# Experts' top-128 search split into two passes, with the merge of the half lists done by bitonic stages in rows

**Profiler page.** How to read it: one execution, slowest core, us unless ns; L and a number is a source line. 1 busy time by engine, 2 the same in 40 slices (tenths; PEclk the granted TensorE clock), 3 DMA queues, 4 the chain that set the end, 5 groups by cost and what they waited for, 6 DMA issues and landing times.

```text
span 2398.4 us, 32202 instructions
## 1 busy us (share of the span) xinstructions
PE 1963.9 (82%) x11449; PEld 947.8 (40%) x11449; DVE 1678.0 (70%) x3478; ACT 1401.9 (58%) x1657; POOL 1153.0 (48%) x700
## 2 busy tenths in 40 slices
PE   7999999999999999640276389988989898989895
PEld 2334343434333434220154135554445454545452
DVE  4677777777777776539732347878878788877674
ACT  3886868686877787500133146665656565656662
POOL 0887878888787989800178212222212222222220
PEclk8999999999999999965589569998989899989996
DMA  4201001010101010130176289997979898989880
GB/s 104 81 20 32 21 20 33 20 33 20 34 19 33 20 29 20 27 84 0 24 152 135 33 278 334 318 326 244 329 244 324 251 325 259 318 260 300 272 264 9
DMA packets 157289, 338.80 MB, mean 141 GB/s; under 512 B 50470, under 2 KB 110156, under 8 KB 124364
## 3 DMA queue, kind: packets, MB, share of 16 engines
q1 hardware_dynamic: 130252, 195.97, 28.3%
q10 hardware_dynamic: 18432, 134.49, 16.2%
q0 software_dynamic: 8448, 6.30, 1.9%
HBM read 168.14 MB, written 150.21 MB: 133 GB/s over the span
## 4 chain that ended last, share of the span: by engine, by line
PE 40%; DVE 17%; POOL 17%; ACT 11%; issue 8%; DMA 5%; SPq 1%; ACTq 0%; DVEq 0%; POOLq 0%
POOL a_S L641 9%; PE ps L1366 6%; PE ps L1344 6%; POOL a_W L646 6%; PE ps L295 6%; PE ps L1382 4%; DMA shift_dram<-c_U 3%; DVE x L1626 3%; PE ps L251 3%; PE ps L313 3%; ACT c_EX L1456 3%; PE ps L335 3%; ACT a_S L571 2%; DVE x L1633 2%; DVE r_idx L763 2%
## 5 line engine op out<-in xcount | busy, mean ns | idle before, releaser
L641 POOL TENSOR_TENSOR a_S<-a_S 128x1024 f32<-128x1024 f32 x256 | 486.4, 1934 | 204.4 <-ACT a_S L576 204.4
L1271 POOL TENSOR_SCALAR x<-x,c_MX 128x512 f32<-128x512 f32 x128 | 200.4, 1565 | 794.0 <-DVE c_MX L1626 794.0
L421 DVE TENSOR_SCALAR a_S<-ps 128x1024 f32<-128x1024 f32 x256 | 301.3, 1219 | 175.9 <-PE ps L295 175.3
L1626 DVE CUSTOM_DVE_ANT_0 x<-ps,c_SK 128x512 f32<-128x512 f32 x512 | 332.9, 688 | 123.4 <-PE ps L1354 121.1
L1444 ACT ACTIVATE c_U<-ps 128x512 f32<-128x512 f32 x512 | 278.0, 596 | 217.6 <-PE ps L1344 177.4
L1456 ACT ACTIVATE c_EX<-ps,eps_cols 128x1024 f32<-128x1024 f32 x256 | 285.1, 1114 | 186.4 <-PE ps L1366 171.2
L1366 PE MATMUL ps<-ident,x 128*128 128x128 f32 x2048 | 291.2, 288 | 63.8 <-ACT c_EX L1456 32.7
L1344 PE MATMUL ps<-c_PM,c_QV 32*128 32x512 f32 x1024 | 327.6, 686 | 9.5 <-ACT c_U L1444 9.2
L1354 PE MATMUL ps<-c_KM,c_QU 32*128 32x512 f32 x1024 | 332.4, 666 | 0.0
L1366 PEld LDWEIGHTS ps<-ident,x 128*128 128x128 f32 x2048 | 241.5, 148 | 220.3 <-issue 173.8
L646 POOL TENSOR_TENSOR a_W<-a_S 128x1024 f32<-128x1024 f32 x128 | 307.5, 2437 | 0.0
(11 more groups left out here) (235 smaller groups left out, 2633.0 us busy)
## 6 DMA issues: line engine op xcount, KB each, us to landing
shift_dram<-c_U ACTq DMA_DIRECT2D x128, 1026.0 KB, 7.7
c_SK<-shift_dram SPq DMA_DIRECT2D x128, 1024.0 KB, 8.5
a_RR<-a_RC SPq DMA_DIRECT2D x256, 64.0 KB, 2.0
e_W<-in_L_ffn_W SPq DMA_DIRECT2D x48, 256.0 KB, 3.1
j_A<-acc_dram SPq DMA_DIRECT2D x32, 256.0 KB, 9.4
acc_dram<-zeros SPq DMA_DIRECT2D x24, 256.0 KB, 3.6
a_QR<-a_R SPq DMA_DIRECT2D x192, 4.0 KB
a_KR<-a_R SPq DMA_DIRECT2D x192, 4.0 KB
```

Source lines behind the costliest of these rows:

```text
L421: e.tensor_scalar(d.S[:, s, 2 * pr + odd, 2 * half:2 * half + 2, :], score_ps[odd][:, :, :], TINY, None, ALU.max).then_inc(d.clamped, 1)
L641: e.tensor_tensor(w, w, w, ALU.mult).then_inc(d.squared, 1)
L1626: e.tensor_tensor_reduce(c.TS[:, s, n, :], c.c_ps[n % 2], c.SK[:, w % NK, n, :], 1.0, -3.0e38, ALU.add, ALU.max, c.MX[:, s, n:n + 1]).then ...
```

**Starting point.**

| What | us |
|---|---|
| Time, median of 3 runs (lowest to highest) | 2408.18 (2407.49 to 2408.87) |
| The profiled execution's own time | 2400.2 |
| Its span | 2398.4 |
| PE busy in the span | 1963.9 (82%) |
| DVE busy | 1678.0 (70%) |
| ACT busy | 1401.9 (58%) |
| POOL busy | 1153.0 (48%) |

**Task.**

```python
x = _layernorm(x + _L0_attn_ref(x, ...))   # distance attention, 16 heads; x is (8, 512, 128)
# _L0_ffn_ref, 48 experts, each takes the best 128 of all 4096 tokens
logits = xf @ Wr.T                          # 4096 x 48
vals, idx = jax.lax.top_k(logits.T, cap)    # cap = 128
w = jax.nn.softmax(vals, axis=-1)
xg = xf[idx]
h = gelu(einsum('ecd,esdm->ecsm', xg, W1) + b1[:, None])
y = einsum('ecsm,esmk->ecsk', h, W2) + b2[:, None]
out = zeros_like(xf).at[idx.reshape(-1)].add(y.reshape(-1, D) * w)
x = _layernorm(x + out)
# then _L1_attn_ref and _L1_ffn_ref, with their layer norms
```

**Modification.** The logits of batches 0 to 6 are made inside the distance attention: x1 of a batch is turned, kept and multiplied by the router's weights two units after the batch's output projection, with 256 columns for each half of the batch. The x1 tile holds one batch in place of eight. The search has two passes: one over the 1280 columns of the first five batches, whose 47 instructions are put into DVE's stream in units 24 to 33 by a table (`EARLY`), and one over the 768 columns of the last three after the attention. Each pass has its lists numbered, merged across the two halves without a transpose, and sorted by 7 bitonic stages on 48 partitions; a last step merges the results of the passes. The router's weights are loaded at the start.

```diff
+def logits_batch(u):
+    return (u - 7) // NG + 1 if u >= 7 and (u - 7) % NG == 0 and (u - 7) // NG < B - 1 else 0
...
-            o = k.x1[:, b * NT:(b + 1) * NT, :]
             for dst in (k.x1_dram, k.acc_dram[0]):
-                e.dma_start(dst[b * T:(b + 1) * T, :].rearrange("(n p) d -> p n d", p=P), o).then_inc(k.x1_stored, 16)
+                e.dma_start(dst[b * T:(b + 1) * T, :].rearrange("(n p) d -> p n d", p=P), k.x1[:, :, :]
+                            ).then_inc(k.x1_stored, 16)
...
-    e.wait_ge(d.b_in, 16)
+    e.wait_ge(d.b_in, 32)
     e.wait_ge(k.constants, 1)
+    e.transpose(prj_ps[:, 0, 4 * H0:4 * H0 + EX], k.r.Wr, k.ident[0:EX, 0:EX])
     e.transpose(prj_ps[0:E0, 0, 0:4 * H0], d.brow[:, :], k.ident[0:4 * H0, 0:4 * H0]).then_inc(d.prj_made, 1)
...
+    def turn_x1(b):
+        bank = bank_of(("turn_x1", b))
+        e.wait_ge(k.x1_made, b + 1)
+        for n in range(NT):
+            t = e.transpose(bank[:, n * P:(n + 1) * P], k.x1[:, n, :], k.ident[:, :])
+        t.then_inc(d.prj_made, 1)
+    def logits(b):
+        bank = bank_of(("logits", b))
+        e.wait_ge(d.prj_read, PRJ["turn_x1", b] + 1)
+        for half in range(2):
+            t = e.matmul(bank[64 * half:64 * half + 64, 0:HB], k.r.WrT[:, :], k.r.x1T[:, half * HB:(half + 1) * HB],
+                         start=True, stop=True)
+        t.then_inc(d.prj_made, 1)
 
     def project_keys(u, pr):
...
+        if logits_batch(u):
+            turn_x1(logits_batch(u) - 1)
         if before:
             apply_pair(u - 1, 0)
...
         if now:
             project_values(u, 1)
+        if logits_batch(u):
+            logits(logits_batch(u) - 1)
         if before:
             apply_pair(u - 1, 1)
...
     def normalise_batch(b):
         e.wait_ge(d.rstd_made, 2 * b + 2)
+        if b:
+            e.wait_ge(d.prj_made, PRJ["turn_x1", b - 1] + 1)
+            e.wait_ge(k.x1_stored, 32 * b)
         for i in range(NT):
-            t = e.tensor_scalar(k.x1[:, b * NT + i, :], d.X[:, b % 3, i, :], d.ln.mv[:, i, 0:1],
+            t = e.tensor_scalar(k.x1[:, i, :], d.X[:, b % 3, i, :], d.ln.mv[:, i, 0:1],
                                 d.ln.rstd[:, i:i + 1], ALU.subtract, ALU.mult)
         t.then_inc(k.x1_made, 1)
...
+    def keep_x1(b):
+        bank = bank_of(("turn_x1", b))
+        if b:
+            e.wait_ge(d.prj_made, PRJ["logits", b - 1] + 1)
+        e.tensor_copy(k.r.x1T[:, :], bank).then_inc(d.prj_read, 1)
+    def keep_logits(b):
+        e.tensor_copy(logits_of(k.r, b), bank_of(("logits", b))[:, 0:HB]).then_inc(d.prj_read, 1)
...
             keep_gate(u - 1, 1)
+        early_picks(e, k, u, 0)
         if now:
             clamp(u, 1)
...
+        if logits_batch(u):
+            keep_x1(logits_batch(u) - 1)
         if before:
             gate(u - 1, 0)
         if after:
             rows_parts(u + 1)
+        early_picks(e, k, u, 1)
         if now:
             clamp(u, 2)
...
             keep_values(u, 0)
+            early_picks(e, k, u, 2)
             clamp(u, 3)
...
+        if logits_batch(u):
+            keep_logits(logits_batch(u) - 1)
         if b >= 0:
             normalise_batch(b)
+        early_picks(e, k, u, 3)
         if 2 <= u < UNITS + 2:
             divide(u - 2)
+        early_picks(e, k, u, 4)
         if before:
             gate(u - 1, 1)
...
 EX, NS, CAP = 48, 4, 128
-HALF = ROWS_ALL // 2
+HB = T // 2
 NB = 8
+FIRST_BATCHES = 5
+BATCHES = (FIRST_BATCHES, B - FIRST_BATCHES)
+ROUNDS = CAP // 8
+PICKS = 3 * ROUNDS - 1
+SORTS = CAP.bit_length() - 1
+MERGE_STEPS = 4
+NUMBERED = (BATCHES[0] + 1, BATCHES[1] + 1)
+LISTED = NUMBERED[0] + MERGE_STEPS + 3 * SORTS
...
+    r.L, r.x1T, lists = k.space[:, T:T + B * HB], k.space[:, T + B * HB:2 * T + B * HB], 2 * T + B * HB
+    r.vals, r.idxf, r.TV0, r.TV1, r.TI0, r.TI1, r.RV, r.RI = (k.space[:, lists + n * CAP:lists + (n + 1) * CAP]
+                                                              for n in range(8))
+    r.TV, r.TI = (r.TV0, r.TV1), (r.TI0, r.TI1)
+    r.ge, r.dif, r.Wr = r.x1T[:, 0:CAP], r.x1T[:, CAP:2 * CAP], r.RV[0:EX, :]
+    r.idx, r.WrT, r.off = k.zeros[:, :].bitcast(U32), sb("r_WrT", [P, 64]), sb("r_off", [P, 2])
...
+def pick(e, k, g, n):
+    r = k.r
+    first = FIRST_BATCHES * HB * g
+    L = r.L[:, first:first + BATCHES[g] * HB]
+    s = slice(8 * (n // 3), 8 * (n // 3) + 8)
+    if n:
+        e.wait_ge(r.picked, PICKS * g + n)
+    elif g == 0:
+        e.wait_ge(k.d.prj_read, PRJ["logits", FIRST_BATCHES - 1] + 1)
+        e.wait_ge(k.zeroed, 16 * (NACC - 1) * NTT // 4)
+    else:
+        e.wait_ge(k.d.prj_read, PRJ["logits", B - 2] + 1)
+        e.wait_ge(r.logits_kept, 1)
+        e.wait_ge(r.merged, LISTED)
+    if n % 3 == 0:
+        e.max(r.vals[:, s], L).then_inc(r.picked, 1)
+    elif n % 3 == 1:
+        e.max_index(r.idx[:, s], r.vals[:, s], L).then_inc(r.picked, 1)
+    else:
+        e.match_replace(L, r.vals[:, s], L, -3.0e38).then_inc(r.picked, 1)
...
+def number_tokens(e, k, g):
+    r, at = k.r, LISTED * g
+    e.wait_ge(r.picked, PICKS * (g + 1))
+    e.wait_ge(r.off_made, 2)
+    e.wait_ge(k.d.prj_made, PRJ["logits", B - 2] + 1)
+    if g:
+        e.wait_ge(r.logits_made, 1)
+    e.tensor_copy(r.idxf, r.idx).then_inc(r.merged, 1)
+    e.wait_ge(r.merged, at + 1)
+    before = r.off[:, g:g + 1].broadcast_to([P, CAP])
+    for b in range(1, BATCHES[g]):
+        e.scalar_tensor_tensor(r.dif[:, :], r.idxf, float(HB * b), before, ALU.is_ge, ALU.add).then_inc(r.merged, 1)
+        e.wait_ge(r.merged, at + 1 + b)
+        before = r.dif[:, :]
+    e.scalar_tensor_tensor(r.idxf, r.dif[:, :], float(HB), r.idxf, ALU.mult, ALU.add).then_inc(r.merged, 1)
+    e.tensor_copy(r.TV1[0:EX, :], r.vals[64:64 + EX, ::-1])
+    e.wait_ge(r.merged, at + 1 + BATCHES[g])
+    e.tensor_copy(r.TI1[0:EX, :], r.idxf[64:64 + EX, ::-1]).then_inc(r.merged, 1)
+def better(e, k, values, places, other_values, other_places, out_values, out_places, at):
+    r, x = k.r, slice(0, EX)
+    e.wait_ge(r.merged, at)
+    e.tensor_tensor(r.ge[x, :], values[x, :], other_values[x, :], ALU.is_ge)
+    e.tensor_tensor(r.dif[x, :], places[x, :], other_places[x, :], ALU.subtract).then_inc(r.merged, 1)
+    e.tensor_tensor(out_values[x, :], values[x, :], other_values[x, :], ALU.max)
+    e.wait_ge(r.merged, at + 1)
+    e.tensor_tensor(r.dif[x, :], r.dif[x, :], r.ge[x, :], ALU.mult).then_inc(r.merged, 1)
+    e.wait_ge(r.merged, at + 2)
+    e.tensor_tensor(out_places[x, :], r.dif[x, :], other_places[x, :], ALU.add).then_inc(r.merged, 1)
+def merge_lists(e, k, g):
+    r = k.r
+    better(e, k, r.vals, r.idxf, r.TV1, r.TI1, r.TV0, r.TI0, LISTED * g + NUMBERED[g] + 1)
+def sort_list(e, k, g, n):
+    r, far = k.r, CAP >> (n + 1)
+    at = LISTED * g + NUMBERED[g] + MERGE_STEPS + 3 * n
+    def in_pairs(ap):
+        return ap[0:EX, :].rearrange("p (m two s) -> p m two s", two=2, s=far)
+    last = g == 0 and n == SORTS - 1
+    v, p = in_pairs(r.TV[n % 2]), in_pairs(r.TI[n % 2])
+    out_v, out_p = (in_pairs(r.RV), in_pairs(r.RI)) if last else (in_pairs(r.TV[1 - n % 2]), in_pairs(r.TI[1 - n % 2]))
+    ge, dif = (t[0:EX, 0:CAP // 2].rearrange("p (m s) -> p m s", s=far) for t in (r.ge, r.dif))
+    more, less = (1, 0) if g == 0 else (0, 1)
+    e.wait_ge(r.merged, at)
+    e.tensor_tensor(ge, v[:, :, 0, :], v[:, :, 1, :], ALU.is_ge)
+    e.tensor_tensor(dif, p[:, :, 0, :], p[:, :, 1, :], ALU.subtract).then_inc(r.merged, 1)
+    e.tensor_tensor(out_v[:, :, more, :], v[:, :, 0, :], v[:, :, 1, :], ALU.max)
+    e.wait_ge(r.merged, at + 1)
+    e.tensor_tensor(dif, dif, ge, ALU.mult).then_inc(r.merged, 1)
+    e.tensor_tensor(out_v[:, :, less, :], v[:, :, 0, :], v[:, :, 1, :], ALU.min)
+    e.wait_ge(r.merged, at + 2)
+    e.tensor_tensor(out_p[:, :, more, :], p[:, :, 1, :], dif, ALU.add)
+    e.tensor_tensor(out_p[:, :, less, :], p[:, :, 0, :], dif, ALU.subtract).then_inc(r.merged, 1)
...
+def early_plan():
+    plan, done = {}, 0
+    for u in range(4 * FIRST_BATCHES + 4, UNITS + 3):
+        for place in range(5):
+            many = EARLY[min(max(u - UNITS + 1, 0), 2)][place]
+            plan[u, place] = (done, min(done + many, PICKS))
+            done = plan[u, place][1]
+    return plan
+EARLY = ((1, 1, 1, 0, 1), (4, 4, 0, 0, 0), (0, 0, 0, 10, 0))
+def early_picks(e, k, u, place):
+    for n in range(*EARLY_PLAN.get((u, place), (0, 0))):
+        pick(e, k, 0, n)
+    if (u, place) == (UNITS + 1, 4):
+        number_tokens(e, k, 0)
+        merge_lists(e, k, 0)
+        for n in range(SORTS):
+            sort_list(e, k, 0, n)
+EARLY_PLAN = early_plan()
...
 def route_pe(e, k, r):
     ps = k.ps
-    for q in range(ROWS_ALL // 512):
-        if q >= 2:
-            e.wait_ge((r.x1T_dve, r.x1T_act)[q % 2], q // 2)
-        for n in range(4):
-            t = e.transpose(ps[0][:, q % 2, n * P:(n + 1) * P], k.x1[:, 4 * q + n, :], k.ident[:, :])
-        t.then_inc(r.x1_turned, 1)
-    e.wait_ge(r.wr_in, 16)
```

(121 more changed lines are left out.)

**Forecast.** The prediction took one serial routing chain (138 us) and an attention with PE, POOL and DVE nearly full as the limits. 2408 - 74 (chain) + 20 (attention) gave about 2354 us, range 2335 to 2378.

**Effect.** Faster: a run takes 2.8% less time than it did.

The changed kernel takes 2336.21 us (median of 4 runs, 2328.23 to 2340.74) against 2408.52 us (4 runs, 2407.49 to 2413.82): ratio 0.9715, 95% interval 0.9688 to 0.9741, 72 us less.

What follows compares the result with a forecast made beforehand.

Steps and rivals of the forecast that it cites:

- 18 us less for turning and logits: Routing after the last x1: one batch left to turn and multiply, about 4 us instead of 21.9, 18 us less.
- 63 us less for the steps: Routing search after the attention: 47 steps over 768 columns make 48 us instead of 111.4, 63 us less.
- 7 us more for list work: End of routing: numbering, merging, seven bitonic stages and last merge take about 12 us instead of 4.9, 7 us more.
- 74 in all: Chain from the last x1 to the first gather, 138 us before: shrinks by about 74 us.
- the estimated 1.03: One search step over 768 columns: about 1.03 us with an estimated fixed part of 0.1 to 0.2 us, 0.89 if scaling fully.
- 20 us charged to the attention: Work moved into the attention: 12 us for search steps plus 8 us for turning and multiplying, added to the time.
- The 8 us for turning x1 and making logits: Attention: turning and multiplying seven batches adds nearly 2 us of PE each; with PE nearly full, 8 us charged.
- The 12 us for the search steps: Units 24 to 31: four steps each, 6 us in 5.7 us of idle DVE time; 1.5 us a unit charged, 12 us.
- The first list's numbering and sorting: Drain of the attention: with the other 15 steps, about 11 us of list work fits where DVE idles.
- The rival: Late attention units and drain: search steps hold POOL and clamps hold up PE, over 85 us, giving 2420 us; slower 0.02.

Runs made afterwards that it cites:

- the edit that should have isolated it: Changed kernel with a_R made from one on-chip tile: 2322.97 us, ratio 0.9677; same edit with the first pass behind the attention: 2393.32 us, ratio 0.9984.

**Why the prediction was right on the chain and too dear on the attention.**

**The main cause, forecast right.** The kernel got faster because 73.6 us of serial routing between the last x1 and the experts' first gather are gone: 138.2 us before, 64.6 us after. The search was a chain of dependent DVE steps with every other engine idle, and five eighths of its columns were known long before. With the first pass put behind the attention, and all else as changed, this stretch is 148.5 us and the kernel takes 2411.05 us, no faster than before (ratio 1.0045, interval 1.0021 to 1.0069). So no gain is left without the overlap. Logits made early save 19.5 us of that stretch, but the second set of steps and the second sorting add 29.8 (11.2 in the steps, 18.6 in the lists). The overlap in turn needs the early logits, so the two are not priced apart.

**The terms of the chain.** The prediction had 18 us less for turning and logits, 63 us less for the steps, 7 us more for list work, 74 in all. Measured: 18.5 us less (21.9 to 3.4), 62.6 us less (111.4 to 48.8; a step is 1.04 us against the estimated 1.03), 7.5 us more (4.9 to 12.4).

**The mis-sized term: 20 us charged to the attention.** The sum was 2408 - 74 + 20 = 2354 us, 18 above the measured 2336.2, which lies at the low edge of the range. The charge had two parts.

The 8 us for turning x1 and making logits on a PE that is 96% busy were wrong: that busy share did not mean that added work lengthens the stage. In the profiled pair the seventeen units from unit 7 to unit 24, five of them with the new turning, took 521.2 us before and 521.1 after. The kernel that has this work in the attention, with the whole first pass behind it, is 10.3 us slower in the median than the kernel before, and its routing chain is 10.3 us longer; within 6 us either way nothing is left over for the attention. The work itself is smaller than the nearly 2 us a batch that the prediction gave it: 0.66 us of turning and 0.65 us of logits. PE has not much more room, though: with both done three times over, 1.7 us of extra PE work a batch, the unit that holds them grew by 1.0 us.

The 12 us for the search steps, 1.5 us in each of eight units, came out in the trace: the seven units from 24 to 31 grew by 10.0 us, from 205.3 to 215.3, and the attention as a whole by 12.8. That it did is in part luck, for the working behind it was off. The prediction took one late unit, 26.5 us, and a window of 60 us with DVE 79% busy, which left 5.7 us of idle DVE time for 6 us of steps, and made DVE as tight as PE. Over the seven units the mean was 29.3 us, DVE was 74% busy (151.2 of 205.3 us) and idle for 7.7 us a unit; with the steps it is 87% busy, not full. The first list's numbering and sorting were forecast to fit in the drain of the attention. They took 10.8 us there and did not quite fit: the last sum began about 1 us late.

What the steps cost from run to run is less sure. With all steps taken out of these units they took 215.9 us: a DVE instruction was held up by POOL twice in them, for 5.1 and 5.7 us, the two units with these holds were 10.3 us longer than in the kernel before, and no hold was where the steps stood. The likeliest reading is that the steps cost 8 to 10 us and shift DVE past a collision that costs about as much without them; the edit that should have isolated it did not remove the hold. By medians, taking the steps out saved from -3 to +14 us of attention in two pairs of kernels, one with the held instruction as it was and one with it made from one input. So their mean cost is open within that.

**The rest of the 18 us.** The profiled pair differs by 60 us, which would give 2348; the medians differ by 72. Two executions of the changed kernel reached unit 24 at 763.6 and 749.2 us, before any search step had run, and took 1216.1 and 1208.2 us behind the first gather; the kernel before varied by 22 us over 13 runs. So about 6 us of the 18 are shown in the profiled pair, most of all by the turning that cost nothing, and 12 lie within what one kernel varies by from run to run. Most of the variation in the attention goes with the hold of one DVE instruction by POOL; whether the hold is its cause stays open, and so does the variation behind the gather.

**The rival did not come.** The prediction's way to a slower time was that the search steps hold POOL. POOL's products kept their mean of 1.93 us among the steps, as they have before the change, and the steps themselves take 1.48 us each beside a busy POOL and 1.49 us where POOL idles. With the four steps of a unit put in one block of 6 us the units kept their length (215.5 against 215.3 us).

**What to carry to other kernels.**

A serial search that runs alone is worth splitting by when its input is known: the steps over the early part can go into the idle gaps of an engine that is already three quarters busy, here at 10 us for 41 us of work in one trace, and perhaps less in the mean. Price the chain by its rows and trust that sum; price what is added to a stage whose engines wait for one another by its cycle, over a whole period of it (here seven units and not one), and not by busy shares. Where one instruction can be held by another engine depending on how the two fall, compare several runs, since one pair of traces can be 12 us off a change of 72.
